# 8-wide heads: values and ones as 32-column strips of the array, four heads of one tile per unit

**Profile.** One profiled execution on the slowest core, in us unless ns is written; L12 is line 12 of the kernel. 1 busy time (PEld: TensorE's weight loads), 2 busy tenths in 40 slices (PEclk: granted clock), 3 DMA queues, 4 the chain that ended last, 5 costly groups with the idle time before them and its releaser, 6 DMA issues. The chain is left out here.

```text
span 3080.9 us, 55981 instructions
## 1 busy us (share of the span) xinstructions
PE 2643.5 (86%) x18914; PEld 2186.7 (71%) x18914; DVE 1952.1 (63%) x5412; ACT 1542.6 (50%) x4063; POOL 541.7 (18%) x549
## 2 busy tenths in 40 slices
PE   6999999458999993999749999999999548999967
PEld 4777778237888883899737777777777326888856
DVE  5777777886877872344326665666565895655644
ACT  4666666354444441444326565655565454544521
POOL 0000000010223223111163311331100000111115
PEclk9999999558999995999969999999999658988979
DMA  5334452000001003777542220240000000000016
GB/s 222 141 141 177 197 213 108 14 7 8 20 22 34 20 19 97 243 217 216 169 108 76 76 69 10 76 134 9 8 1 1 1 0 14 15 18 11 15 59 185
DMA packets 111802, 244.41 MB, mean 79 GB/s; under 512 B 14849, under 2 KB 53536, under 8 KB 111404
## 3 DMA queue, kind: packets, MB, share of 16 engines
q1 hardware_dynamic: 82204, 206.16, 18.9%
q0 software_dynamic: 29328, 34.77, 4.6%
HBM read 97.08 MB, written 144.70 MB: 78 GB/s over the span
## 5 line engine op out<-in xcount | busy, mean ns | idle before, releaser
L925 DVE COPY L_uT<-L_pv 128x256 f32<-128x256 f32 (+1 forms) x384 | 197.1, 513 | 200.5 <-PE L_pv L741 200.0
L729 PEld LDWEIGHTS L_turned<-ident,L_prob 128*128 128x128 f32 x1536 | 185.4, 141 | 184.9 <-issue 169.3
L756 PE MATMUL L_acc<-L_vo,L_uT 128*128 128x128 f32 x2048 | 290.5, 276 | 0.1
L1542 PE MATMUL L_scores<-L_Kx,L_QT 128*128 128x128 f32 x2048 | 285.6, 285 | 3.0 <-ACT L_Kx L1668 3.0
L1675 ACT COPY L_probT<-L_turned 128x512 f32<-128x512 f32 x256 | 150.1, 586 | 266.6 <-PE L_turned L1552 266.2
L1542 PEld LDWEIGHTS L_scores<-L_Kx,L_QT 128*128 128x128 f32 x2048 | 274.1, 201 | 10.2 <-DVE L_prob L1765 4.1
L1563 PEld LDWEIGHTS L_pv<-L_V,L_probT 128*128 128x128 f32 x2048 | 261.9, 200 | 25.3 <-DVE L_on L1780 20.8
L704 PE MATMUL L_proj<-L_kvT,near 128*128 128x512 f32 x512 | 275.0, 619 | 4.6 <-ACT L_QT L847 2.3
L1563 PE MATMUL L_pv<-L_V,L_probT 128*128 128x9 f32 x2048 | 259.5, 254 | 19.8 <-DVE L_on L1780 18.9
L920 DVE TENSOR_TENSOR L_prob<-L_prob,L_rs 128x512 f32<-128x512 f32 x384 | 265.7, 692 | 13.2
L863 ACT COPY L_probT<-L_turned 128x512 f32<-128x512 f32 x384 | 225.4, 587 | 97.0 <-PE L_turned L729 96.9
(11 more groups left out here) (385 smaller groups left out, 5303.8 us busy)
## 6 DMA issues: line engine op xcount, KB each, us to landing
moe_rows_out<-zeros SPq DMA_DIRECT2D x8, 5376.0 KB, 27.8
moe_rows_in<-zeros SPq DMA_DIRECT2D x8, 4608.0 KB, 15.4
top_rows_in<-zeros SPq DMA_DIRECT2D x8, 4352.0 KB, 15.3
L1f_w_up<-in_L_w SPq DMA_DIRECT2D x79, 256.0 KB, 3.1
L1f_w_dn<-in_L_w SPq DMA_DIRECT2D x79, 256.0 KB, 3.4
L1f_xs<-moe_rows_in SPq DMA_DIRECT2D x79, 144.0 KB, 2.2
moe_rows_out<-L1f_ys POOLq DMA_DIRECT2D x79, 128.0 KB, 3.4
L3f_xs<-top_rows_in SPq DMA_DIRECT2D x23, 272.0 KB, 2.7
```

The lines of the kernel that those rows point to most:

```text
L729: ins = nc.tensor.transpose(pt[:, i * P:(i + 1) * P], prob[:, q % 4, i * P:(i + 1) * P], c.ident[:, :])
L756: ins = nc.tensor.matmul(acc[:, b * P:(b + 1) * P], uT[:, q % 4, i, :], vo[:, 2 * m + h, :], start=False, stop=m == M - 1 and h == 1, skip ...
L925: nc.vector.tensor_copy(uT[:, q % 4, :, :].rearrange("p b k -> p (b k)"), po[:, 0:TU * P])\
L1542: ins = nc.tensor.matmul(bank[:, b * P:(b + 1) * P], QT[:, u, j, b * P:(b + 1) * P], Kx[:, u, r, b * P:(b + 1) * P], start=mask_row is Non ...
```

**Old kernel.**

- median of 3 runs: 3075.77 us (3073.38 to 3084.56)
- the profiled execution: 3082.47 us, span 3080.9 us
- busy share of the span: PE 86%, PE weight loads 71%, DVE 63%, ACT 50%, POOL 18%
- granted PE clock, mean of the span: 0.907
- first and last score matmul of the two attentions: 708.7 us and 2950.0 us
- windows 705 to 1140 us (in L1) and 2530 to 2950 us (L3): PE busy 400.27 of 435 us, 376.76 of 420 us

**Computes.**

```python
def _L1_xattn_ref(query, key, value, mask, Wq, bq, Wk, bk, Wv, bv, Wo, bo, rel_emb):
    D_MODEL, NUM_HEADS = 128, 16
    D_K = D_MODEL // NUM_HEADS
    Q = proj(query, Wq, bq)
    K = proj(key, Wk, bk)
    V = proj(value, Wv, bv)
    scores = jnp.einsum('bhqd,bhkd->bhqk', Q, K) / jnp.sqrt(jnp.float32(dk))
    scores = scores + bias[None]                 # rel_emb by the distance of query and key
    scores = jnp.where(mask == 0, -jnp.inf, scores)
    weights = jnp.nan_to_num(jax.nn.softmax(scores, axis=-1), nan=0.0)
    context = jnp.einsum('bhqk,bhkd->bhqd', weights, V)
    return context.transpose(0, 2, 1, 3).reshape(B, S, D) @ Wo.T + bo
...
x = x + jnp.tanh(g_xattn[1]) * _L1_xattn_ref(_layernorm(x, axis=-1), ctx_1024, ctx_1024, mask_Bx1x1xS2_ik0, ...)
...
x = x + jnp.tanh(g_xattn[3]) * _L3_xattn_ref(...)   # the same without mask and rel_emb
```

**Change tried.** It rewrites `attention8`.

- A unit is now four heads (one in each quarter of the width, `j`) of one tile, instead of one head of four tiles. There are still 16 units in a group.
- In the product with the values, the operands change places: values and ones are the weights, as strips of 32 columns of the array that write to 32 partitions each, and the transposed probabilities stream (128 columns). There are 8 such matmuls in a unit, 4 with values and 4 with ones, where there were 4. The output comes out transposed, so the transposes of the output (`turn_out`) and their copy go; the ones give the denominator on every output partition, and DVE divides once per tile.
- Queries carry the negative scale, so scores are negated. DVE takes a minimum (`least`) and no longer subtracts; ACT does four exponentials of 128x128 in a unit, each with the minimum as its bias, straight from the score bank in L3 and from the biased copy in `prob` in L1, instead of one of 128x512.
- The four quadrant copies of the queries move from ACT to DVE; GpSimd clears two more tiles at the start; the score banks are two instead of three; the mask's sign is turned.

```diff
-    NS = 3 if route else 4
+    NQ = GB * NR
+    WIN = 32
+    AT = WIN - DK
+    SPAN = AT + WIN
...
+        Vx = sb("Vx", [P, UN, GB, HEADS, SPAN])
+        Ox = sb("Ox", [P, UN, GB, SPAN])
...
+                nc.gpsimd.memset(Ox[:, :, :, :], 0.0)
+                nc.gpsimd.memset(Vx[:, :, :, :, :], 0.0).then_inc(zeros_set.sem, 1)
...
-                def scores(t, u, q):
-                    r, j = q // NR, q % NR
+                def scores(t, u, q, begun):
+                    b, r = q // NR, q % NR
...
-                    pe.wait_ge(shifted.sem, shifted.at(t, bank_freed(q)))
+                    if begun and rel_bias is not None:
+                        pe.wait_ge(biased.sem, biased.at(t, q - 1))
+                    elif begun:
+                        pe.wait_ge(exp_done.sem, exp_done.at(t, q - 1))
+                    bank = sc[q % 2]
+                    tile = slice(b * P, (b + 1) * P)
...
-                    for b in range(GB):
-                        ins = nc.tensor.matmul(bank[:, b * P:(b + 1) * P],
-                                               QT[:, u, j, b * P:(b + 1) * P], Kx[:, u, r, b * P:(b + 1) * P],
+                    for j in range(NR):
+                        ins = nc.tensor.matmul(bank[:, j * P:(j + 1) * P], QT[:, u, j, tile], Kx[:, u, r, tile],
                                                start=mask_row is None, stop=True, skip_group_check=mask_row is not None)
...
                 def pv(t, u, q, first):
-                    for b in range(GB):
-                        col = (b * HQ + q % HQ) * (DK + 1)
-                        ins = nc.tensor.matmul(po[:, col:col + DK + 1], probT[:, q % 2, b * P:(b + 1) * P],
-                                               V[:, u, b, 4 * j + r, :], start=True, stop=True)
+                    window = slice(AT - DK * r, SPAN - DK * r)
+                    for part in range(2):
+                        for j in range(NR):
+                            values = Vx[:, u, b, NR * j + r, window] if part == 0 else Ox[:, u, b, window]
+                            ins = nc.tensor.matmul(po[b % 2][WIN * j:WIN * (j + 1), part * P:(part + 1) * P], values,
+                                                   probT[:, q % 2, j * P:(j + 1) * P], start=r + part == 0, stop=r == NR - 1,
+                                                   skip_group_check=True)
...
-                def turn_out(t, n):
...
                 def exp(t, q):
-                    act.wait_ge(shifted.sem, shifted.at(t, q + 1))
-                    nc.scalar.activation(prob[:, q % 2, :], prob[:, q % 2, :], ACT.Exp).then_inc(exp_done.sem, 1)
+                    act.wait_ge(min_done.sem, min_done.at(t, q + 1))
+                    for j in range(NR):
+                        cols = slice(j * P, (j + 1) * P)
+                        src = prob[:, q % 4, cols] if rel_bias is not None else sc[q % 2][:, cols]
+                        ins = nc.scalar.activation(prob[:, q % 4, cols], src, ACT.Exp, bias=mn[:, q % 4, j:j + 1],
+                                                   scale=-1.0)
+                    ins.then_inc(exp_done.sem, 1)
...
-                def shift(t, q, first):
+                def least(t, q):
...
-                        nc.vector.tensor_tensor(view, view, rel_bias[:, h, :].unsqueeze(1).to_broadcast([P, GB, P]),
-                                                ALU.add).then_inc(biased.sem, 1)
+                        nc.vector.tensor_tensor(kept, view, heads, ALU.add).then_inc(biased.sem, 1)
...
-                    nc.vector.tensor_reduce(mx[:, q % 2, :], view, AX.X, ALU.max).then_inc(max_done.sem, 1)
...
-                    nc.vector.tensor_tensor(dst, view, mx[:, q % 2, :].unsqueeze(2).to_broadcast([P, GB, P]),
-                                            ALU.subtract).then_inc(shifted.sem, 1)
+                    nc.vector.tensor_reduce(mn[:, q % 4, :], view, AX.X, ALU.min).then_inc(min_done.sem, 1)
...
+                def finish_tile(t, u, b):
+                    dve.wait_ge(pv_ready.sem, pv_ready.at(t, b + 1))
+                    nc.vector.reciprocal(rec[:, b % 2, :], po[b % 2][:, P:2 * P]).then_inc(recip_done.sem, 1)
+                    dve.wait_ge(recip_done.sem, recip_done.at(t, b + 1))
+                    nc.vector.tensor_tensor(onT[:, u, b * P:(b + 1) * P], po[b % 2][:, 0:P], rec[:, b % 2, :], ALU.mult)\
+                        .then_inc(tile_out.sem, 1)
```

More of the change, by code:

```diff
@@ L1359, in attention8 @@
     NR = 4
-    NQ = HEADS
-    HQ = 8
-    NS = 3 if route else 4
-    AHEAD = 2
-    TG = NQ + 1
-    UG = 3
+    NQ = GB * NR
+    WIN = 32
+    AT = WIN - DK
+    SPAN = AT + WIN
     SCALE = float(DK) ** -0.5
     TINY = 1e-30
[L1370 to L1386, removed]
+    STATS, APPLY, NORM, QUERIES, KEYS, VALUES = 1, 2, 4, 6, 8, 12
+    OUT, ADD = 3, 5
+    RT = dict(stats=6, apply=8, turn=9, logits=10, choose=11, exp=12, rank=12, weigh=12, place=13, wt=14, bias=15,
+              add=15)
     with ExitStack() as ctx:
@@ L1395, in attention8 @@
         pj = ps("proj")
-        sc = [ps(f"scores{i}") for i in range(NS)]
+        sc = [ps(f"scores{i}") for i in range(2)]
         pt = ps("turned")
-        po = ps("pv")
+        po = [ps(f"pv{i}") for i in range(2)]
         va = ps("va")
-        rt = ps("route") if route else None
+        rt = ps("route")
         QT = sb("QT", [P, UN, NR, W])
         Kx = sb("Kx", [P, UN, NR, W])
-        V = sb("V", [P, UN, GB, HEADS, DK + 1])
+        Vx = sb("Vx", [P, UN, GB, HEADS, SPAN])
+        Ox = sb("Ox", [P, UN, GB, SPAN])
         bqs = sb("bqs", [P, 1])
         bks = sb("bks", [P, NR])
-        prob = sb("prob", [P, 2, W])
+        prob = sb("prob", [P, 4, W])
         probT = sb("probT", [P, 2, W])
[L1408 to L1412, removed]
+        mn = sb("mn", [P, 4, NR])
+        rec = sb("rec", [P, 2, P])
+        onT = sb("onT", [P, UN, W])
         ctxT = sb("ctxT", [P, UN, W])
@@ L1417, in attention8 @@
         nx = Norm(nc, ctx, S, name, groups=NG)
-        zeros_set = S.new("c_zeros_set", groups=1)
+        zeros_set = S.new("c_zeros_set", per=2, groups=1)
         biases_set = S.new("c_biases_set", groups=1)
-        proj_ready = S.new("c_proj_ready", per=2)
-        proj_used = S.new("c_proj_used", per=UG, credit=1)
+        q_ready = S.new("c_q_ready")
+        k_ready = S.new("c_k_ready")
+        norm_copied = S.new("c_norm_copied")
+        q_copied = S.new("c_q_copied")
+        k_copied = S.new("c_k_copied")
         v_ready = S.new("c_v_ready")
@@ L1427, in attention8 @@
         biased = S.new("c_biased", per=NQ if rel_bias is not None else 0)
-        max_done = S.new("c_max_done", per=NQ)
-        shifted = S.new("c_shifted", per=NQ, credit=4)
+        min_done = S.new("c_min_done", per=NQ)
         exp_done = S.new("c_exp_done", per=NQ)
[L1431 to L1436, removed]
+        turned = S.new("c_turned", per=NQ)
+        turned_used = S.new("c_turned_used", per=NQ)
+        pv_ready = S.new("c_pv_ready", per=GB)
+        recip_done = S.new("c_recip_done", per=GB)
+        tile_out = S.new("c_tile_out", per=GB)
         out_ready = S.new("c_out_ready")
@@ L1487, in send, with project_q, project_k @@
                     route.scatter_pool(nc, pool, t)
-                def group(t, u, first, last):
-                    if not last:
+                for t in range(NG):
+                    if t + 1 < NG:
                         nx.rstd_pool(nc, pool, t + 1, c.minus_half)
                         if mask_row is not None:
-                            column = c.ident[:, bass.ds(t + (mask_row + 1), 1)]
-                            nc.gpsimd.tensor_copy(pick[:, 1 - u, :], column.to_broadcast([P, P]))\
+                            k = mask_row + t + 1
+                            nc.gpsimd.tensor_copy(pick[:, (t + 1) % UN, :], c.ident[:, k:k + 1].to_broadcast([P, P]))\
                                 .then_inc(mask_ready.sem, 1)
-                    if route and not first:
+                    if t > 0:
                         send(t - 1, va_used.at(t, 1))
[L1499 to L1506, removed]
+                send(NG - 1, va_used.at(NG - 1, 2))
             @block.tensor
             def _(pe):
[L1510 to L1515, removed]
+                def project_q(t, u):
+                    pe.wait_ge(norm_copied.sem, norm_copied.at(t))
+                    nc.tensor.matmul(pj[:, :], wq, nx.out[:, u, :], start=True, stop=True).then_inc(q_ready.sem, 1)
+                def project_k(t, u):
                     pe.wait_ge(load[u].sem, load_at(t, u))
-                    pe.wait_ge(proj_used.sem, n)
-                    nc.tensor.matmul(pj[:, :], wk, ctxT[:, u, :], start=True, stop=True)\
-                        .then_inc(proj_ready.sem, 1)
+                    pe.wait_ge(q_copied.sem, q_copied.at(t))
+                    nc.tensor.matmul(pj[:, :], wk, ctxT[:, u, :], start=True, stop=True).then_inc(k_ready.sem, 1)
                 def project_v(t, u, n):
@@ L1575, in project_out @@
```

(160 more changed lines are left out.)

64 lines of the change are left out of this document (21 added, 43 removed).

**Outcome.** Run time went down by 1.2%.

The kernel after takes 3042.86 us (median of 4 runs, 3039.0 to 3045.07) against 3078.24 us for the kernel before in the same comparison: ratio 0.9883, 95% interval 0.986 to 0.9905. That is 1.2% faster. The forecast was 2991 us, a gain of 85 us; the gain is about 35 us.

What follows compares the result with a forecast made beforehand. TensorE was taken to bound both attentions, with ScalarE close behind; 52 us less in L1 plus 37 us in L3, about 89 us, minus 4 us for clears, gave 2991 us, range 2890 to 3110 us.

Steps and rivals of the forecast that it cites:

- 52 us of gain: L1 attention: a unit goes from 3.61 to about 3.2 us, over 128 units, 52 us less.
- TensorE's waits: Both attentions: DVE loses a 0.69 us subtraction per unit, shortening the chain behind each score bank; removes some waits, most in L1.
- the output transposes: Both attentions: the transposes of the output go, 0.45 us per group.
- the 0.4 us per unit forecast for L1: L1 attention: an average unit, work between units included, falls from 3.61 to about 3.2 us.
- A lower clock: Risk: tight alternation of ScalarE and TensorE over two score banks, with a lower granted clock, could eat the gain; unsized.
- cap the gain: ScalarE per unit: 2.2 us instead of 1.22, about 2.5 with key copies and routing; caps the gain near 2.6 us per unit.
- The product with the values: Per unit: 16 records of 128 streamed columns take an estimated 0.7 us, 0.1 to 0.2 us less than before.
- the strips overlap: Product with the values: four strips side by side take 0.45 to 0.9 us, against 1.8 us one after another.
- 37 us: L3 attention: a unit goes from 3.19 to about 2.9 us, over 128 units, 37 us less.
- The larger clears at the start: Larger clears at the start give back 4 us of the gain.
- 200 us more than 3076 us: Strongest rival: strips don't overlap, 256 units end 200 us slower, near 3260 us; slower at all had chance 0.20.

**Why the prediction was wrong.**

The prediction had the direction right and the size wrong: 85 us of gain forecast, about 35 us measured. L1, for which 52 us of gain were forecast, took 5.8 us longer.

The step that failed is the one on TensorE's waits. The forecast said that DVE, without its subtraction, would shorten the chain behind each score bank and so remove waits of TensorE, most in L1. The product and the output transposes made only 0.1 to 0.2 us of the 0.4 us per unit forecast for L1; the rest rested on these waits and was priced from no row. Between the first and the last score matmul of L1, PE was busy for 21.4 us less (380.3 us, before 401.8 us), but it stood idle for 23.1 us more (58.7 us, before 35.6 us).

**The main cause: the schedule constants, 27 us in L1.** The change also moved the steps between the units, and neither the diff as shown nor the sum of the prediction had them:

```diff
-        STATS, APPLY, NORM, QUERIES, KEYS, VALUES = 4, 6, 8, 10, 12, 12
+    STATS, APPLY, NORM, QUERIES, KEYS, VALUES = 1, 2, 4, 6, 8, 12
```

DVE now normalises the next group's tokens (the next four sequences) in unit 2 of 16, not in unit 6. For this it needs a reciprocal square root from GpSimd, and in L1 GpSimd is then still sending 16 blocks of rows of the previous group, about 1.26 us each, 20 us in all. The timeline of L1 after:

```profile
889.17 0.96 POOL L254 DMA_INDIRECT moe_rows_in<-L1r_rows,moe_idx  x1 [0.30 <-issue]
889.67 0.38 PE L1515 MATMUL L_scores<-masks,L_pick 128*128 128x512 bf16 x1
889.89 1.05 PE L1519 MATMUL L_scores<-L_Kx,L_QT 128*128 128x128 f32 x8
890.15 1.04 POOL L122 TENSOR_TENSOR L_ln_rs<-L_ln_ve,minus_half 128x4 f32<-128x4 f32 x1
891.17 0.28 POOL L1475 CAST L_pick<-ident 128x128 bf16<-128x128 f32 x1
891.32 1.11 DVE L130 TENSOR_SCALAR L_ln_xn<-x,L_ln_mv,L_ln_rs 128x128 f32 x4 [4.88 <-POOL L_ln_rs L122]
892.35 0.69 DVE L1716 TENSOR_TENSOR L_prob<-L_scores,near 128x512 f32<-128x512 f32 x1
892.49 0.66 PE L137 MATMUL L_proj<-ident,L_ln_xn 128*128 128x128 f32 x4 [1.55 <-DVE L_ln_xn L130]
```

The square root stands right behind the last scatter. The bias of the next scores (L1716) comes right behind the norm on DVE and waits with it, and so do the exponentials and the transposes that need it. It shows in the groups, too: from the second projection of the keys in L1 to the third, before any rows are sent, it took 42.4 us after and 53.1 us before; from each to the next behind that, with rows being sent, 59 to 63 us after and 55 to 61 us before. With the norm put back to unit 5, what hangs on it moved along and nothing else changed, the kernel took 3020.3 us, 27 us less by the ratios to the kernel before (0.9794 instead of 0.9883); with the norm put forward in the old kernel, that one took 3102.7 us instead of 3083.5 us. In L3, where a group sends 4 blocks of rows and not 16, DVE waited 4.1 us in all.

The wait costs more than its own length, because the granted clock falls too. L1 from its first to its last score matmul, the kernel after and then the same with the later norm:

```profile
714.30:1153.30 439.00, 380.33 (x4078) 301.88 (x4077) 301.00 (x808) 254.17 (x691) 108.80 (x117) 0.93 0.07 21
712.50:1125.50 413.00, 368.29 (x4079) 292.60 (x4078) 300.42 (x808) 254.60 (x690) 108.75 (x117) 0.96 0.07 23
```

(The columns are those of the windows below: length, then busy time and records of PE, weight loads, DVE, ACT and POOL, then the granted clock.) Of the 26.0 us that the later norm gave back there, 14.0 us are idle time of PE and 12.0 us are busy time, for the same number of records, at a mean granted clock of 0.96 instead of 0.93. The kernel before had 0.96. A lower clock was among the forecast's risks, but it expected it from an alternation of ScalarE and TensorE.

**Second, in L1: ScalarE's queue, not its load.** The forecast feared that 2.2 us of ScalarE per unit would cap the gain. Four exponentials overlap: they keep it busy for 1.28 us per unit, not 1.6 us, and the copy for 0.58 us. With all its other work in L1 it is busy for 162.3 of 300 us, or 2.05 us per unit where 2.5 us were forecast, and idles for the rest. What it does cost is order: the router's copies stand behind the exponentials, and PE waits for them (9.3 and 7.8 us). With these copies ahead of the exponentials, and the later norm, the kernel took 3001.7 us, by the ratios 12 us less than with the later norm alone (0.9755 and 0.9794; the intervals just overlap). With both, L1's scores spread over 397 us against 437 us before; so 40 of the forecast 52 us were there to be had. No run gave the other 12 us.

**The product with the values: right.** The forecast took 0.7 us for the 16 records as an estimate; it is 0.58 us, where the old product took 0.81 us. That the strips overlap was forecast and is shown: with 20 of 32 records on one strip a unit's product took 2.30 us, with 8 on each 1.01 us. The Trainium skill, in "TensorE: Matmul & The Clock Gate", section "Part 3: Packing small matmuls — row/col tiling", says that matmuls in different 32-column tiles of the array run concurrently, and gives 2.38x for three of them at 512 streamed columns; these two runs agree that they overlap.

**But a unit of L3 gained 0.08 us, not 0.23 us.** The scores took 0.09 us and the transposes 0.06 us longer than before. The time goes at the changes between full-width matmuls and strips: 0.17 us ahead of the strips' first weight load, 0.20 us ahead of the next scores' load. How much in all can be estimated: with 4, 8 and 20 records on the fullest strip the product took 0.58, 1.01 and 2.30 us, so a record there costs 0.1075 us, and 4 of them 0.43 us. With the old 0.90 us of scores and 0.47 us of transposes that makes 1.80 us, and a unit took 2.10 us; so some 0.30 us of each unit go into the two changes. The forecast had no term for this.

**L3 gained more than forecast, 49 us against 37 us, in part by the clock.** Between two projections of the keys an undisturbed group takes 42.2 us instead of 46.8 us. 16 units give 1.3 us of that, the output transposes that went 1.3 us (2660.50 to 2661.81 us before, their wait of 0.68 us included; the forecast had 0.45 us). The remaining 2 us were not taken apart; PE's idle time in such a group fell from 2.3 to 0.8 us in all. Twice in L3 PE stands still for 3.0 to 3.6 us and the granted clock falls, before (until 2707.4 and 2814.9 us) as after (until 2706.9 and 2796.1 us). Before, it stayed at half (1.2 of 2.4 GHz) for over 20 us each time; windows of the kernel before, 10 us each:

```profile
core 0: us, PE busy (x) PEld busy (x) DVE busy (x) ACT busy (x) POOL busy (x), PEclk, DMA share, GB/s
2710.00:2720.00 10.00, 9.32 (x45) 8.92 (x45) 2.77 (x4) 2.82 (x5) 0.00 (x0) 0.50 0.00 0
2720.00:2730.00 10.00, 10.00 (x42) 8.47 (x40) 2.71 (x12) 2.23 (x4) 1.04 (x1) 0.50 0.00 0
```

and of the kernel after:

```profile
2700.00:2710.00 10.00, 6.99 (x76) 5.87 (x78) 2.78 (x9) 4.54 (x15) 3.95 (x4) 0.83 0.17 59
2710.00:2720.00 10.00, 10.00 (x122) 7.95 (x115) 5.72 (x20) 6.50 (x20) 1.05 (x1) 1.00 0.01 2
```

The two groups with a stop took 60.6 and 59.3 us before and 46.6 and 48.4 us after. Over an undisturbed group that is 26.3 us of loss before and 10.6 us after: 15.7 of the 49 us. No term of the forecast had them; without them L3 would have gained some 34 us and the whole kernel some 20 us, so that the total came as near as it did is in part luck. Why the clock came back 3 and 6 us behind the restart of PE after, and only after more than 20 us before, was not isolated: from 2720 to 2730 us PE was busy all the time in the kernel before too, and stayed at the lower level. The fewer records there (42 instead of 122) are in part the effect of the lower clock; at the full clock the kernel before leaves some 75 to 90.

**The larger clears at the start** were put at 4 us in all by the forecast. The clear of Vx takes 6.07 us in each attention, and the first scores come 3.7 us later in L1 and 6.6 us later in L3, counted from the clear of QT: 10.3 us.

A sum in the forecast was off, with no effect on the rest: 200 us more than 3076 us is 3276 us, not near 3260 us.

**What to carry to other kernels.**

Read a diff for the constants that place work in a software pipeline, and not only for the work itself: a step that is moved earlier meets whatever its supplier is doing then, here 20 us of scatters on GpSimd, and what stands behind it on its own engine waits with it. A wait can cost more than its length when the granted clock falls with it, here 26 us for 14 us of idle time. Where one stage gains and its twin does not, compare the waits of the two, and look for what only one of them has. When some matmuls use strips of the array and others all of it, count the changes between the two, and take the time of the strips from the one with the longest queue.

**What the hardware showed that was not expected.**

- Strips of 32 columns run side by side in both orders of issue that were run: values and ones strip by strip took 0.59 us per unit, going round the strips 0.58 us. The product's time was 0.15 us plus 0.1075 us for each record on the fullest strip (0.58, 1.01 and 2.30 us for 4, 8 and 20).
- A 128-column f32 record with weights of 128 columns goes at 0.10 to 0.11 us, whether it streams 128 columns (scores, 0.90 us for 8) or 9 (the old product, 0.81 us for 8).
- Going from full width to strips and back left the weight loads idle for 0.17 us and 0.20 us and cost about 0.30 us of a unit of 2.10 us; a unit of L3 gained 0.08 us, where its product was 0.23 us shorter.
- With the norm's wait gone from L1, PE was idle there for 14.0 us less, and busy for 12.0 us less with the same number of records, at a granted clock of 0.96 instead of 0.93.
- Doubling the strips' work cost 0.43 us per unit in L3 (1.01 against 0.58 us) but only some 67 us in the whole kernel, against 110 us for 256 units: L1 grew by 16.4 us only, as its idle time took much of the extra work.
